# Filler products on TensorE in the head, another order of loads and first jobs, and large jobs of a step put at other units

### What does this kernel compute?

```
h    = layernorm(x)
q    = h as 32 heads of 8;  k = v = ctx as 8 heads of 8;  4 query heads share one k/v head
attn = softmax(q k^T / sqrt(8)) v
x    = x + tanh(g_xattn) * attn
h    = layernorm(x)
hid  = relu((h @ sign(up_w)^T) * up_scale)             # 256 -> 1024
x    = x + tanh(g_ffn) * (hid @ sign(down_w)^T) * down_scale * output_scale
```

### Which lines change?

- After keys(0), after the first stack and ahead of the loop, and in most units of steps -2 and -1, TensorE transposes the identity, a constant (`warm`), into a bank that is not in use. The function `warm` was there before, with 14 such products at the very start.
- The second part of the context is loaded ahead of batches 1 to 3 of x. VectorE handles it (`high_rest(1)`) before keys_out(0) and the statistics of batches 1 to 3; ScalarE does its part (`middle`) before batch 1's layer norm. The first stack of batch 1 is in unit 6 of step -2, the second in unit 0 of step -1.
- Three memsets of VA on GpSimd go from step -1 to the start; inverse_roots(2) goes from step 0 to step -1.
- In the main loop the stacks, `queries_back`, `shift_back` and `normalise` are in other units of a step, and one of the two copies of QT of a batch is VectorE's from batch 2 on (both were ScalarE's). GpSimd does `add_attention` first in a step.

```diff
--- before.py
+++ after.py
@@ -188,8 +188,8 @@
                 sp.dma_start(X[:, STAT[n], :], x[STAT[n], :, :].rearrange("b s f -> s b f")).then_inc(ld_x[n], 16)
 
             load_context(0)
+            load_context(1)
             load_tokens(1)
-            load_context(1)
             load_tokens(2)
             sp.dma_start(UW[:, :, :], up_w.rearrange("(k p) f -> p k f", p=128)).then_inc(ld_w[0], 16)
             for n in range(3, NG + 1):
@@ -275,11 +275,14 @@
                                         ALU.subtract).then_inc(mp_ready, 1)
 
             inverse_roots(0)
+            va = [VA[:, :, s * 128:s * 128 + 128].rearrange("p b (j c) -> p b j c", c=32) for s in range(2)]
+            nc.gpsimd.memset(va[0][:, :, :, D:D + 1], 1.0).then_inc(v_ready, 1)
+            nc.gpsimd.memset(va[1][:, :, :, 16 + D:17 + D], 1.0).then_inc(v_ready, 1)
+            nc.gpsimd.memset(va[0][:, :, :, D + 1:32], 0.0).then_inc(v_ready, 1)
             for r in range(2):
                 pool.wait_ge(hi_ready, r + 1)
                 low_queries(0, slice(16 * r, 16 * r + 16))
             inverse_roots(1)
-            va = [VA[:, :, s * 128:s * 128 + 128].rearrange("p b (j c) -> p b j c", c=32) for s in range(2)]
             pool.wait_ge(hi_ready, halves_of(1))
             low_queries(1, slice(0, QH))
             layer_norm(2, 1)
@@ -290,19 +293,17 @@
             for t in range(-1, B + 1):
                 if has(t, 1):
                     shift_halves(t + 1, 0)
-                if t in (0, 1, 4):
-                    inverse_roots({0: 2, 1: 3, 4: 4}[t])
+                if has(t, -2):
+                    add_attention(t - 2)
                 if has(t, 4):
                     layer_norm(t + 4, 1 if t + 4 < GB else (t + 4) // GB + 1)
-                    high_queries(t + 4)
-                if has(t, -2):
-                    add_attention(t - 2)
                 if has(t, 1):
                     shift_halves(t + 1, 1)
+                if t in (-1, 1, 4):
+                    inverse_roots({-1: 2, 1: 3, 4: 4}[t])
+                if has(t, 4):
+                    high_queries(t + 4)
                 if t == -1:
-                    nc.gpsimd.memset(va[0][:, :, :, D:D + 1], 1.0).then_inc(v_ready, 1)
-                    nc.gpsimd.memset(va[1][:, :, :, 16 + D:17 + D], 1.0).then_inc(v_ready, 1)
-                    nc.gpsimd.memset(va[0][:, :, :, D + 1:32], 0.0).then_inc(v_ready, 1)
                     nc.gpsimd.memset(va[1][:, :, :, 0:16], 0.0).then_inc(v_ready, 1)
                     nc.gpsimd.memset(va[1][:, :, :, 17 + D:32], 0.0).then_inc(v_ready, 1)
                 if has(t, 4):
@@ -408,12 +409,13 @@
             act.wait_ge(ld_g, 32)
             nc.scalar.activation(TX[:, :], GX[:, :], ACT.Tanh).then_inc(tx_ready, 1)
             nc.scalar.activation(TF[:, :], GF[:, :], ACT.Tanh).then_inc(tx_ready, 1)
-            layer_norm(1, 1)
-            high_queries(1, slice(0, QH))
             act.wait_ge(qtr_done, 2)
             nc.scalar.copy(QT[0][:, 2:4, :].rearrange("p a n -> p (a n)"),
                            QBANK[1][:, 0:1024]).then_inc(qt_ready[1], 1)
+            middle()
             keys_out(1)
+            layer_norm(1, 1)
+            high_queries(1, slice(0, QH))
 
             for t in range(-2, B + 1):
                 for c in range(NC):
@@ -423,24 +425,20 @@
                             act.wait_ge(pv_done, 2 * (t - 2) + c // 4 + 1)
                         nc.scalar.activation(P[t % 2][:, c, :], PT_[c % 2][:, :], ACT.Exp,
                                              scale=SCALE).then_inc(exp_done, 1)
-                    if c == 2 and has(t, 2) and t > -2:
+                    if c == 1 and has(t, 2) and t > -2:
                         stacked_out(t + 2, 1)
-                    if c == 4 and has(t, -1):
+                    if c == 3 and has(t, -1):
                         act.wait_ge(pv_done, 2 * t)
                         nc.scalar.copy(OS[(t - 1) % 2][:, :], PO[:, :]).then_inc(os_ready, 1)
-                    if c == 6 and has(t, 3):
-                        stacked_out(t + 3, 0)
-                    if t == -2:
-                        if c == 5:
-                            middle()
-                        if c == 7:
-                            values()
+                    if t == -2 and c == 6:
+                        stacked_out(1, 0)
+                        values()
                     if t == -1:
                         if c in (3, 4, 7):
                             keys_out({3: 2, 4: 3, 7: 4}[c])
                     if t in (0, 1) and c in (1, 6):
                         sign(0, 2 * t + c // 6)
-                    if t == 1 and c == 4:
+                    if t == 1 and c == 2:
                         keys_out(6)
                     if t in (2, 3) and c in (1, 6):
                         sign(1, 2 * (t - 2) + c // 6)
@@ -606,6 +604,14 @@
                     dve.wait_ge(m_ld[hf], 16 * b)
                 nc.vector.tensor_copy(MT[hf][:, :], PXh[0:32, 0:128]).then_inc(mt_ready, 1)
 
+            def stacked_out(b, r):
+
+                dve.wait_ge(qtr_done, 2 * b + r + 1)
+                if b >= 3:
+                    dve.wait_ge(t_done, NC * (b - 3) + 4 * r + 4)
+                nc.vector.tensor_copy(QT[b % 3][:, 2 * r:2 * r + 2, :].rearrange("p a n -> p (a n)"),
+                                      PQh[:, 0:1024]).then_inc(qt_ready[r], 1)
+
             by_head = PX[:, :].rearrange("p (g c s r) -> p g c s r", g=G, c=4, s=2)
 
             def normalise(b):
@@ -628,29 +634,31 @@
             dve.wait_ge(k_r1, 1)
             nc.vector.tensor_copy(KP[:, KROWS[0], 0, D:2 * D], KR[:, KROWS[0], :]).then_inc(k_mid, 1)
             low_twice(0)
+            high_rest(1)
+            keys_out(0)
+            dve.wait_ge(qtr_done, 1)
+            nc.vector.tensor_copy(QT[0][:, 0:2, :].rearrange("p a n -> p (a n)"),
+                                  QBANK[0][:, 0:1024]).then_inc(qt_ready[0], 1)
             for b in range(1, GB):
                 statistics(b, 1)
             aggregates(1)
-            keys_out(0)
-            offsets(1)
-            dve.wait_ge(qtr_done, 1)
-            nc.vector.tensor_copy(QT[0][:, 0:2, :].rearrange("p a n -> p (a n)"),
-                                  QBANK[0][:, 0:1024]).then_inc(qt_ready[0], 1)
             largest_scale()
-            high_rest(1)
 
             for t in range(-2, B + 1):
                 for c in range(NC):
                     if 0 <= NC * (t + 1) + c + 4 < NC * B:
                         maxima(NC * (t + 1) + c + 4)
-                    if c == 1 and has(t, -2):
+                    if c == 1 and has(t, 0):
+                        shift_out(t, 1)
+                    if c == 4 and has(t, -2):
                         normalise(t - 2)
-                    if c == 4 and has(t, 1):
+                    if c == 5 and has(t, 1):
                         shift_out(t + 1, 0)
-                    if c == 7 and has(t, 1):
-                        shift_out(t + 1, 1)
+                    if c == 7 and has(t, 3) and t > -2:
+                        stacked_out(t + 3, 0)
                     if t == -2:
                         if c == 4:
+                            offsets(1)
                             largest_of_all()
                         if c == 5:
                             low_twice(1)
@@ -663,7 +671,7 @@
                             aggregates(2)
                     if t == 0 and c == 0:
                         offsets(2)
-                    if t in (0, 2) and c == 4:
+                    if t in (0, 2) and c == 2:
                         keys_out(5 + t)
                     if t in (0, 3) and c < GB:
                         statistics(STAT[3 + (t == 3)].start + c, 3 + (t == 3))
@@ -887,10 +895,13 @@
 
             warm(PX, 14)
             keys(0)
+            warm(PX, 9)
             stack(0, 0, QBANK[0])
+            warm(PX, 1)
             stack(0, 1, QBANK[1])
             keys(1)
-            pe.wait_ge(k_out[1], 1)
+            pe.wait_ge(k_out[0], 1)
+            warm(PO, 3)
 
             for t in range(-2, B + 1):
                 for c in range(NC):
@@ -900,40 +911,50 @@
                         scores(NC * (t + 1) + c + 7)
                     if t == -2:
                         if c == 3:
+                            pe.wait_ge(k_out[1], 1)
                             pe.wait_ge(um_ready, 1)
                             nc.tensor.transpose(PX[0:1, 0:128], um[:, :], IDF[:, :]).then_inc(umt_done, 1)
                         if c == 5:
                             pe.wait_ge(uma_ready, 1)
                             nc.tensor.matmul(PX[:, 256:257], ones[:, :], uma[:, :], start=True,
                                              stop=True).then_inc(umb_done, 1)
-                    if c == 0 and has(t, -2):
+                        if c == 6:
+                            stack(1, 0, PQh)
+                    if t == -2 and c > 0 and c != 6:
+                        warm(PO, 2)
```

(42 more changed lines are left out.)

### What does the profiler show before the change?

The page is one execution under the profiler, slowest core; times in us unless marked ns, Lnnn a source line. Parts: engine busy times, 40 slices in busy tenths (PEclk is TensorE's granted clock), DMA queues, the critical chain, the costliest instruction groups (busy, mean ns, idle before and its releaser), DMA issues.

```text
span 238.9 us, 4971 instructions
## 1 busy us (share of the span) xinstructions
PE 204.6 (86%) x1809; PEld 117.2 (49%) x1809; DVE 173.0 (72%) x396; ACT 163.3 (68%) x267; POOL 98.9 (41%) x208
## 2 busy tenths in 40 slices
PE   5556967869888999999999999899998999899992
PEld 4434634434445444553545454434365567466561
DVE  7649536654798777868777878984677987968535
ACT  1680554597797988888888887674837475683870
POOL 2482585453657866767676722441050020020000
PEclk9755555597999999999999999999999999999999
DMA  3991000000000000000000000000000200200202
GB/s 110 268 364 75 1 1 1 5 1 5 1 1 5 3 4 1 7 3 4 3 5 4 4 3 4 3 4 3 0 3 0 82 8 0 89 3 1 88 3 88
DMA packets 10616, 7.54 MB, mean 32 GB/s; under 512 B 5088, under 2 KB 10336, under 8 KB 10592
## 3 DMA queue, kind: packets, MB, share of 16 engines
q1 hardware_dynamic: 8832, 6.95, 9.1%
q10 hardware_dynamic: 1760, 0.27, 0.8%
HBM read 4.86 MB, written 2.10 MB: 29 GB/s over the span
## 4 chain that ended last, share of the span: by engine, by line
PE 51%; DVE 24%; ACT 11%; issue 7%; POOL 4%; ACTq 2%; DVEq 0%; POOLq 0%
PE PO L812 10%; PE PS L784 8%; DVE NM L600 7%; PE PT L798 7%; PE PS L884 6%; PE PQ L768 5%; ACT P L424 4%; PE PT L969 4%; PE PX L820 3%; DVE HP L594 2%; DVE YS L731 2%; DVE X L735 2%; DVE RC L614 2%; ACT QT L381 2%; DVE ST L560 2%
## 5 line engine op out<-in xcount | busy, mean ns | idle before, releaser
L424 ACT ACTIVATE P<-PT 128x512 f32<-128x512 f32 x128 | 73.5, 602 | 30.4 <-PE PT L798 30.2
L600 DVE TENSOR_REDUCE NM<-PS 128x4 f32<-128x512 f32 x128 | 81.6, 674 | 3.1 <-PE PS L784 3.1
L784 PE MATMUL PS<-KTA,QT 64*128 64x128 bf16 x512 | 52.3, 235 | 14.5 <-DVE NM L600 10.8
L798 PE MATMUL PT<-QT,KTA 64*128 64x512 f16 x128 | 48.3, 406 | 3.2 <-ACT P L424 3.2
L784 PEld LDWEIGHTS PS<-KTA,QT 64*128 64x128 f16 x512 | 31.5, 101 | 26.1 <-issue 13.7
L812 PE MATMUL PO<-P,VA 128*32 128x512 f32 x256 | 36.1, 632 | 0.2 <-ACT OS L430 0.2
L381 ACT COPY QT<-PQ 128x1024 f16<-128x1024 f16 x30 | 30.2, 1008 | 8.6 <-PE PQ L768 8.6
L884 PE MATMUL PS<-XT,UT 128*128 128x512 f16 x128 | 31.9, 380 | 0.0
L389 ACT ACTIVATE HF<-PS,UN 128x512 f32<-128x512 f32 x29 | 20.0, 689 | 16.7 <-PE PS L884 15.4
L798 PEld LDWEIGHTS PT<-QT,KTA 64*128 64x128 bf16 x128 | 12.1, 96 | 39.1 <-ACT P L424 22.5
L594 DVE TENSOR_TENSOR HP<-HF,HP 128x512 f16<-128x512 f32 x32 | 22.0, 689 | 11.9 <-ACT HP L398 11.7
(11 more groups left out here) (110 smaller groups left out, 254.5 us busy)
## 6 DMA issues: line engine op xcount, KB each, us to landing
out<-X SPq DMA_DIRECT2D x16, 128.0 KB, 1.7
X<-in_x SPq DMA_DIRECT2D x3, 512.0 KB, 8.8
UW<-in_L_ffn_up_weight SPq DMA_DIRECT2D x1, 1024.0 KB, 9.0
DW<-in_L_ffn_down_weight SPq DMA_DIRECT2D x1, 1024.0 KB, 9.9
QT<-MT SPq DMA_DIRECT2D x32, 8.0 KB
X<-in_x SPq DMA_DIRECT2D x1, 384.0 KB, 4.9
CTX<-in_ctx SPq DMA_DIRECT2D x1, 384.0 KB, 7.5
X<-in_x ACTq DMA_DIRECT2D x1, 128.0 KB, 2.6
```

The source lines that it names most:

```text
L424: nc.scalar.activation(P[t % 2][:, c, :], PT_[c % 2][:, :], ACT.Exp, scale=SCALE).then_inc(exp_done, 1)
L600: nc.vector.tensor_reduce(NM[b % 2][:, c // 4, c % 2, c // 2 % 2, :], PS_[u % 3][:, :].rearrange("p (g t) -> p g t", g=G), AX.X, ALU.max, ...
L784: last = nc.tensor.matmul(PS_[u % 3][:, g * 128:(g + 1) * 128], QT[b % 3][rows, c // 2, g * 128:(g + 1) * 128], KTA[rows, b, c // 2 * 128: ...
L798: nc.tensor.matmul(PT_[c % 2][:, :], KTA[rows, b, c // 2 * 128:c // 2 * 128 + 128], QT[b % 3][rows, c // 2, :], start=True, stop=True).the ...
```

### How fast was the old version?

| | |
|---|---|
| time, median of 3 | 240.72 us (240.29 to 242.21) |
| profiled execution | 240.8 us, span 238.9 us |
| PE busy | 204.6 us (86%) |
| DVE busy | 173.0 us (72%) |
| ACT busy | 163.3 us (68%) |
| POOL busy | 98.9 us (41%) |

### Faster or slower?

Faster: a run takes 3.8% less time than it did.

| | before | changed |
|---|---|---|
| median | 241.31 us (240.29 to 242.21, 4 runs) | 233.99 us (231.05 to 235.93, 4 runs) |
| ratio | | 0.9618, 95% interval 0.9514 to 0.9722 |
| profiled execution | 240.8 us, span 238.9 us | 231.05 us, span 229.3 us |
| PE / DVE / ACT / POOL busy | 204.6 / 173.0 / 163.3 / 98.9 us | 200.5 / 183.7 / 150.5 / 98.8 us |

Measured once more, the changed kernel had the ratio 0.9569 (0.9521 to 0.9616).

The account below looks back on a forecast made before the run. The prediction took the head as bound by a chain of dependent jobs, stretched by TensorE's half clock, and the loop by TensorE's 94% load. Sum: 240.7 - 5 (head) - 3.5 (loop) = 232 us, range 225 to 239.

Parts of the forecast that it names:

- The fillers bring the clock back to 1.00 for most of the head: Head, 14 to 37 us: added identity transposes keep TensorE's clock at 1.00; about 5 us off, less about 1.5 us queueing.
- the case for a slower kernel that had been named beside the forecast: Head fillers never raise clock; loop copy on VectorE delays maxima, steps 0.2 us longer: 244 us; slower by over 1% 0.08.
- The memsets and the reciprocal root of group 2 leave the chain: Head: three of five VA memsets run while GpSimd waits, the root runs a step earlier; 1.5 us off.
- TensorE is 94% busy in the loop, so a step can shrink to 7.4 us: Main loop: TensorE's load limits a step to about 7.4 us from 7.7; 0.25 us over 14 steps, minus 3.5 us.
- The step shrinks since one copy of QT goes from ScalarE to VectorE: Main loop: a 1.0 us copy leaves ScalarE, taking about 0.69 us on VectorE; ScalarE gets slack, part of minus 3.5 us.
- From 186 us on nothing changes: End of the kernel, from 186 us on: no change in time claimed.

### Why the prediction had the time and not the reasons

The changed kernel took 233.99 us against 241.31, ratio 0.9618, and 232 us had been forecast. The main cause of the gain is the loop: a plain step fell from 7.79 to 6.53 us, 10.2 us over eight steps, because jobs stand in other units of a step. With the head put back as before and no fillers the kernel still took 230.90 us, ratio 0.9602. That the sum came out near the truth was luck: its terms were wrong in both directions.

- **The fillers bring the clock back to 1.00 for most of the head: minus 5 us, less 1.5 us that real jobs queue behind them.** This step failed. The full clock lasted longer than before, up to 16.4 us instead of 9.6, but from there to 33.5 us it was 0.50, just where the chain of waits is TensorE's alone (18.3 to 33.1 us). TensorE was busy for 6.00 of 6 us from 24 us on, and the first exponential came at 33.1 us instead of 32.3. Without the fillers, all else as changed, it came at 27.8 us and the kernel took 226.74 us, ratio 0.9437: the fillers cost 3 to 4.5 us. At half clock one of them took 0.40 us in the chain and a pair 0.62 us, 2.2 us in all: of the case for a slower kernel that had been named beside the forecast, this half, fillers at half clock ahead of real jobs, came true, though a pair took 0.69 us against 0.44 at the full clock, and not the double. The other 3.1 us of the earlier first exponential are an estimate, by difference, of what the clock gave, which without fillers was back at 24.1 us. Whether the fillers kept it down isn't shown: the two traces are at different levels already at 8 us, ahead of the first added filler, and with the fillers, and with the copy of QT back on ScalarE, it was back at 26.8 us and the first exponential came at 30.6 us. In the kernel before, the same number of fillers alone changed nothing that can be measured (1.0045, 0.9997 to 1.0092), although the clock was full for 10 us more of the head. The term was also too large in itself: from 14 to 37 us TensorE had 8.6 us of the chain of the kernel before, not some 10, and half of that, 4.3 us, is an estimate of the most that the full clock could give back.

- On that clock, TensorE was busy for 83 to 100% of each microsecond from 8 to 14 us and for 72% and 96% of the next two, all at 2.4 GHz; it stood nearly still from 16 to 17 us (10% busy), and in that microsecond the grant fell to 1.2 GHz. The Trainium skill's page "TensorE: Matmul & The Clock Gate", section "What's actually happening", says that the gate is set by how busy the array has recently been. The trace agrees up to there; from 24 to 30 us it doesn't: TensorE was busy for 6.00 of 6 us and the grant stayed at 1.2 GHz. Why is open.

- **The memsets and the reciprocal root of group 2 leave the chain: minus 1.5 us.** The direction held. Neither is in the new chain, and the new order of loads and first jobs as a whole, without the fillers, is worth 4 us (ratio 0.9602 with the old head, 0.9437 with the new one). Part of that may be the clock, which was back at 28.2 us in the one trace and at 24.1 us in the other. What the memsets and the root are worth alone wasn't measured.

- **TensorE is 94% busy in the loop, so a step can shrink to 7.4 us: minus 3.5 us.** This step failed, by the size of the loop's term: a step shrank to 6.53 us. (It had been read as 7.7 us and was 7.79, and from 7.7 to 7.4 are 0.3 us and not the 0.25 of the sum.) The 94% hid room. After the change TensorE is busy for 18.00 of 18 us instead of 17.00, but with 219 products instead of 189, each as long as before (217 ns for the scores, 385 for the shifted product, 603 for the sums), and with 17% more weight loads (10.42 us of PEld against 8.88). The Trainium skill's "Perfetto Trace Analysis", section "Identifying the Most-Contended Engine", says that the busy share of matmuls is no good measure of how near TensorE is to its limit and that the share of weight loads is one; these numbers agree. What held the step was an order, and the chain of waits of the kernel before shows it: once in each step of 7.79 us it left TensorE between queries_back and the next scores, for normalise and a row maximum on VectorE (1.5 us). In the changed kernel's loop the chain holds TensorE's products alone.

- **The step shrinks since one copy of QT goes from ScalarE to VectorE.** This step failed. The copy alone left the kernel before at 241.16 us (ratio 1.0037) with a step of 7.79 us. With the copy put back to ScalarE in the changed kernel the step was 6.82 us instead of 6.53. So 0.97 us of the step come from the places and 0.3 us from the copy, and those only once the places are right; in the whole time these 0.3 us don't show (ratio 0.9584, 0.9497 to 0.9671, against 0.9618 and 0.9569). Of the places, the four jobs around PX (queries_back, normalise and both shift_out), moved alone in the kernel before, brought the step to 7.37 us; the rest, to 6.82 us, came with the new units of stacks, shift_back, sums and ScalarE's copies and with GpSimd's new order, which weren't separated from each other.

- **From 186 us on nothing changes.** True within 0.8 us of the feed-forward part, but the steps just ahead of it were left out of the sum, and they give 6.1 us back: from batch 12 to batch 15 the kernel before took 23.0 us and the changed one 29.1. The place of normalise that is right in a plain step is wrong in step 14, where it stands behind the low part of XH on VectorE (1.23 us), which has to wait for ScalarE's cast. In the kernel without fillers TensorE's shift_back waited for normalise for 2.0 us, the clock then fell (0.53 from 140 to 142 us), and products behind that wait took 1.86 us instead of 1.00. With normalise two units earlier in that one step, the clock stayed at 1.00, the kernel without fillers fell from 226.74 to 223.54 us (ratio 0.9437 to 0.9238), and the stretch from 29.0 to 25.5 us. The other 2.5 us of the loss are open. 1.8 of them lie one step earlier, where VectorE is busy for 9.27 of 9.63 us; that its load is their cause was not tried. The kernel before with the four jobs around PX moved alone shows the same loss: a step 0.42 us shorter, and the same total (1.0031), since from batch 12 to 15 it lost 3.9 us.

In sum, by the profiled executions, of which the changed kernel's is its fastest: +0.8 us up to the first exponential, -7.0 while the pipeline fills, -10.2 in the plain steps, +6.1 ahead of the feed-forward part, +0.8 behind it, -9.6 us in all before rounding. The 7.0 us are not the new head's, as the kernel with its head as before fills in 48.5 us too, against 55.3. How they divide between the shorter steps and the later course of the clock wasn't measured.

### What carries over to other kernels?

In a software pipeline (here three engines were 94, 85 and 78% busy in the loop) the busy shares don't say how far a step can shrink, and neither do an engine's waits by themselves. Follow the chain of waits through one step. Where it leaves the busiest engine it names the jobs that are in the wrong place: here queries_back, normalise and a row maximum, 1.5 us on VectorE in a step of 7.79. Put each of them a few units behind the one that feeds it, before any job is moved to another engine, and read the chain again: here it then ran through ScalarE. A place that is right in the plain steps has to be looked at again in the last steps, where other jobs join. Fillers for the clock are to be timed by themselves: they stand in line with real jobs, and at half clock a pair of them took 0.69 us instead of 0.44.

### What had not been expected of the hardware

The course of the clock isn't fixed by the program. Two traces of the same instructions up to there, the kernel before and the same with the four jobs around PX moved, differ from the start: eight weight loads for the keys took 0.45 us at 6.2 us in the one and 0.77 us at 6.1 us in the other, and four for the scores 0.34 us at 14.1 us and 0.22 us at 13.9 us. So the one ran its first jobs at the full clock and these scores at half of it, and the other the other way round.

A trace can also lack its first clock entries, and then shows 1.00 and has too high a mean. The changed kernel with its old head and no fillers shows 1.00 from its start and a mean of 0.968, but eight weight loads took 0.77 us up to 27 us and 0.45 us from 28.7 us on. The length of such a group shows the level where the column can't.
